# Block-sparse attention: the products with the values in three runs per group of heads instead of five

**Trace summary.** The page is one execution under the profiler, slowest core; times in us unless marked ns, Lnnn a source line. Parts: engine busy times, 40 slices in busy tenths (PEclk is TensorE's granted clock), DMA queues, the critical chain, the costliest instruction groups (busy, mean ns, idle before and its releaser), DMA issues. The chain is left out here.

```text
span 1368.4 us, 34733 instructions
## 1 busy us (share of the span) xinstructions
PE 1282.7 (94%) x11332; PEld 1070.0 (78%) x11332; DVE 1022.2 (75%) x2073; ACT 758.5 (55%) x1138; POOL 653.6 (48%) x729
## 2 busy tenths in 40 slices
PE   6989769999999999999999976899999999999997
PEld 5877657777777777777777754798898889899886
DVE  4975346666666666666766624999999999999996
ACT  3333214565655556565655653666666666666663
POOL 9257112222221122222211005898888888888874
PEclk9999886999999999999999996999999999999999
DMA  7999998788888888888888224222222223222200
GB/s 244 314 315 317 261 274 105 112 121 119 120 118 114 124 123 112 118 121 117 119 119 114 49 89 93 48 74 69 62 70 70 62 67 73 63 62 71 65 32 28
DMA packets 182529, 162.38 MB, mean 119 GB/s; under 512 B 86608, under 2 KB 154832, under 8 KB 176336
## 3 DMA queue, kind: packets, MB, share of 16 engines
q1 hardware_dynamic: 182480, 161.75, 58.7%
HBM read 90.18 MB, written 61.54 MB: 111 GB/s over the span
## 5 line engine op out<-in xcount | busy, mean ns | idle before, releaser
L868 ACT ACTIVATE at_prob<-at_exp_ps 128x1024 f32<-128x1024 f32 x320 | 310.5, 1022 | 191.4 <-PE at_exp_ps L701 191.4
L924 DVE TENSOR_REDUCE at_mx<-at_max_ps 128x2 f32<-128x384 f32 x480 | 248.8, 550 | 115.0 <-PE at_max_ps L686 113.0
L205 POOL CAST at_qs<-at_q_in 64x2048 fp32r<-64x2048 f32 x64 | 121.1, 1892 | 444.8 <-PE at_exp_ps L701 404.1
L701 PE MATMUL at_exp_ps<-at_qs,at_ks 128*128 128x128 f32 (+2 forms) x1056 | 208.0, 336 | 1.9 <-DMA at_qs<-at_m_lo 1.9
L686 PEld LDWEIGHTS at_max_ps<-at_ks,at_qs 128*128 128x128 f32 x992 | 153.4, 197 | 60.2 <-issue 22.9
L718 PE MATMUL at_o_ps<-at_prob,at_vals 128*17 128x64 f32 (+3 forms) x4608 | 199.8, 286 | 0.0
L686 PE MATMUL at_max_ps<-at_ks,at_qs 128*128 128x192 f32 (+1 forms) x992 | 188.5, 297 | 11.6 <-PEq L243 9.2
L701 PEld LDWEIGHTS at_exp_ps<-at_qs,at_ks 128*128 128x128 f32 x1056 | 154.3, 196 | 14.7 <-DMA at_qs<-at_m_lo 2.2
L718 PEld LDWEIGHTS at_o_ps<-at_prob,at_vals 128*17 128x17 f32 x4608 | 123.4, 98 | 47.4 <-issue 20.0
L1137 PE MATMUL fi_gu_ps<-wide,fi_ax_hi 128*128 128x512 f32 (+1 forms) x384 | 144.9, 377 | 1.8 <-DVE fi_h L1323 1.8
L1241 ACT ACTIVATE fi_hs<-fi_hn 128x704 f32<-128x704 f32 x64 | 50.8, 794 | 171.1 <-DVE fi_hn L1345 171.1
(11 more groups left out here) (137 smaller groups left out, 2790.0 us busy)
## 6 DMA issues: line engine op xcount, KB each, us to landing
parts<-wide SPq DMA_DIRECT2D x64, 512.0 KB, 5.4
at_q_in<-parts SPq DMA_DIRECT2D x192, 128.0 KB, 8.0
at_ks<-parts SPq DMA_DIRECT2D x192, 128.0 KB, 4.8
v_scr<-pr_v_out SPq DMA_DIRECT2D x32, 272.0 KB, 6.6
at_vals<-v_scr SPq DMA_DIRECT2D x64, 136.0 KB, 7.9
fi_x_kept<-fi_x SPq DMA_DIRECT2D x64, 136.0 KB, 2.1
pr_x_in<-in_L_attn_x_dram SPq DMA_DIRECT2D x16, 512.0 KB, 7.1
attn_scr<-at_attn SPq DMA_DIRECT2D x64, 128.0 KB, 6.3
```

The source lines that it names most:

```text
L205: pool.tensor_copy(heads.qs[buf][rows, :, j], heads.q_in[buf][rows].rearrange("p (b i) -> p b i", i=BLK)).then_inc(heads.q_spread, 1)
L701: return pe.matmul(exp_ps[u % 2][:, at:at + n * P], k[:, t * P:(t + 1) * P], q[:, first:first + n].rearrange("p b j i -> p (b j i)"), star ...
L868: act.activation(prob[:, u], exp_ps[u % 2][:], ACT.Exp, scale=SCALE).then_inc(exp_done, 1)
L924: dve.tensor_reduce(mx[buf][:, 2 * w + 1:2 * w + 3], max_ps[v % 2][:, 0:2 * WIN].rearrange("p (i k) -> p i k", i=2), AX.X, ALU.max).then_i ...
```

**Old kernel.**

| | us |
|---|---|
| time, median of 3 (1377.94 to 1381.85) | 1378.79 |
| the profiled execution | 1370.48 |
| its span | 1368.4 |
| PE busy in the span | 1282.7 (94%) |
| DVE busy in the span | 1022.2 (75%) |
| ACT busy in the span | 758.5 (55%) |

**Task.**

```python
q, k, v = ...                          # (B, H, N, 16), blocks of 64: qb, kb, vb
att0 = einsum('bhqd,bhkd->bhqk', qb[:, :, 0], k) * scale       # block 0 of queries sees every key
out0 = softmax(att0) @ v
# block i > 0 of queries sees the key blocks i-1, i, i+1
att = einsum('bhnqd,bhnwkd->bhnqwk', qb[:, :, 1:], kw) * scale
outw = einsum('bhnqwk,bhnwkd->bhnqd', softmax(att), vw)
x = layernorm(x + concat(out0, outw) @ Wo + bo)
...                                    # feed-forward part, second layer norm
```

**Modification.** Two calls move inside the loop body of TensorE. `values_first(g, buf, turn, 0)` goes from behind the turning of the previous group's output to just ahead of `values_first(g, buf, turn, 1)`. The windows 1 and 2 go from behind maxima units 2 and 3 to just ahead of windows 3 and 4. With `values_tail` of the group before, a group then has three runs of products with the values. No instruction is added or removed, the order of maxima, scores and transposes among themselves stays, and the other engines' programs stay.

```diff
@@ -819,12 +819,11 @@
                 max_next(14, 16)
                 if has_prev:
                     turn_values(g - 1, 1)
-                values_first(g, buf, turn, 0)
-
                 max_next(16, 18)
                 exp_unit(g, buf, 4)
                 exp_unit(g, buf, 5)
                 max_next(18, 20)
+                values_first(g, buf, turn, 0)
                 values_first(g, buf, turn, 1)
                 values_edge(g, buf, 0)
 
@@ -834,13 +833,12 @@
                 exp_unit(g, buf, 6)
                 exp_unit(g, buf, 7)
                 max_over_next(2, 4)
-                values_window(g, buf, 1)
-                values_window(g, buf, 2)
-
                 max_over_next(4, 6)
                 exp_unit(g, buf, 8)
                 exp_unit(g, buf, 9)
                 max_over_next(6, 8)
+                values_window(g, buf, 1)
+                values_window(g, buf, 2)
                 values_window(g, buf, 3)
                 values_window(g, buf, 4, 0, 2, last_=True)
```

**Outcome.** New time over old: 1.0162, so slower.

The changed kernel takes 1402.40 us (median of 4, 1399.20 to 1403.83) against 1378.56 us before (median of 4): ratio 1.0162, 95% interval 1.0140 to 1.0184. It is slower by 23.8 us.

The account below looks back on a forecast made before the run. TensorE was taken to set the pace in attention, its two maxima buffers coming free only at VectorE's pace. A net loss of 0.9 us times 27 groups gave 24 us: 1379 + 24 = 1403 us, range 1391 to 1413.

Parts of the forecast that it names:

- The step for the first half: First half of a group: last maxima unit waits for VectorE's division and two reductions; joined values runs end 0.65 us later.
- The step for the second half: Second half of a group: sixth maxima unit needs the fourth reduction behind the split; the products' run ends 0.3 us later.
- The loss per group: On the path that sets the end, each attention group loses about 0.9 us, already net of the saved starts.
- The term for the saved starts: TensorE's runs of products: two of five starts fall away, saving 0.2 to 0.3 us per group.
- groups at a lower granted clock lose less: Among 32 attention groups, those with slower TensorE but unslowed VectorE lose less, as do first and last; 27 were counted.
- One reading: TensorE in attention: it never stands between 400 and 630 us, while VectorE works 157 of 230 us.
- The rival forecast: VectorE starts reductions earlier and keeps up; only saved starts remain, 32 times 0.25 us, for 1371 us; chance of faster 0.07.

**Why the time went up, and why the prediction was right.**

**The main cause.** The maxima units of TensorE use two buffers, and nearly every buffer is given back by a reduction of 0.55 to 0.69 us on VectorE. The moved products, about 1 us in each half of the group, were the time in which VectorE caught up. With the products gathered at the end of each half, TensorE ran through its maxima units faster than the reductions, stood for them, and did the products afterwards. A group takes 18.91 us instead of 18.15, and 28 steady groups make 21.1 of the 23.8 us. With the reductions shortened (64 of 192 columns, 128 of 512), and so the maxima taken over a part of the keys, the order of before and the changed order took 1354.38 and 1354.49 us, so the loss is VectorE's pace and not the long runs themselves. Each move alone made the kernel slower: that of the first half to 1394.20 us, that of the windows to 1386.11 us, against 1376.96 us.

**The step for the first half held.** The forecast said that the last maxima unit of the first half (unit 19; they are counted from 0) waits until VectorE has done its division and two more reductions, and so starts at 309.3 us in the time of the trace before. In the changed trace the unit starts 0.06 us after the second of these reductions has ended, and 2.76 us after the output's turning, which is 309.18 in that time. Forecast were 0.65 us of loss, measured 0.54.

**The step for the second half held.** The sixth maxima unit of the second half was to wait for the fourth reduction. It starts 0.06 us after that has ended (514.42 and 514.36 us). Forecast were 0.3 us, measured 0.22.

**The loss per group was sized too high, by 0.14 us.** The forecast added up to about 0.9 us; measured are 0.76. In the first half the gathered products start at 309.61 us in the time of the trace before, where 309.75 were reckoned. In the second half they take 1.71 us, where 1.8 were reckoned.

**The term for the saved starts was sized too low.** The forecast said 0.2 to 0.3 us a group for two of five starts of a run of products. With short reductions, from start to start, the first half's two runs took 1.00 and 1.22 us apart and 2.11 us together, the second half's 0.99 and 0.78 us apart and 1.64 us together: 0.11 and 0.13 us saved. Between the turned output and what follows it went 0.17 us more. That is 0.41 us a group. In the changed kernel the 0.17 us do not move the end: TensorE waits there for VectorE in any case, 0.39 us (0.75 us from the turned output to the maxima, where 0.36 would do). The Trainium skill, "TensorEngine Tiling (Array Packing)", Key Properties, says that a change of tiling mode drains TensorE; these 0.11 to 0.13 us for each run taken away agree with it, though no run here parts a drain from what else the start of a run costs.

**The loss outside the steady groups was left out, and that the total fits is partly luck.** 0.9 us times 27 gave 24 us; measured are 0.76 us in 28 steady groups and 2.7 us elsewhere. So a loss per group that was too high and a rest that was put at nothing offset each other, and the forecast came within 1 us. That groups at a lower granted clock lose less was not shown: the stretch up to the fourth split of the maxima ends at 274.4 to 284.8 us in the profiles of all orders, and only one profile of each exists. How the 2.7 us arise stays open; with short reductions too the changed order lost about 2 us outside these groups.

**One reading was wrong.** The forecast took "busy 230 of 230 us" to mean that TensorE never stood before. It did: the weight loads of the kernel before waited 19.0 us for reductions between 280 and 780 us, and with short reductions in the unchanged order a group took 17.53 us instead of 18.15, 0.62 us less. The sum did not suffer, since it compared the places of rows in time and not busy times. The account can be read from the two halves of a group, from the turned output to the turned maxima and from there to the next group's first scores: 4.77 and 6.31 us before, 5.31 and 6.53 us in the changed kernel, 4.68 and 5.77 us with short reductions in the unchanged order, nearly without waits. It is about 0.63 us of waits a group before (4.77 + 6.31 - 4.68 - 5.77); about 1.8 us after, if the 0.41 us saved are taken off (5.31 + 6.53 - 4.68 - 5.77 + 0.41); so waits grew by 1.2 us and savings gave back 0.41, which leaves the 0.76.

**The rival forecast fell.** That VectorE would keep up, for 1371 us, needed it to start its reductions earlier. It did so only a little: reduction 16 starts 1.69 us after the output's turning instead of 2.04 us. Then there is no more room, since VectorE runs in an unbroken chain from reduction 14 to 17 with the division in it. Putting the division behind the chain gave back 0.29 us a group (1394.35 us in all); the other 0.6 us of waits in the first half, ahead of units 16 and 17, stayed.

**ScalarE was no cause here.** In the waits of the weight loads of the changed kernel between 280 and 780 us it is not named. With short reductions in the changed order it holds about 0.1 us a group.

**What to carry to other kernels.**

Work that stands between the uses of a pair of buffers is not in the way: it is the time in which the other engine gives them back. Before gathering it into one run to save the switches (0.13 and 0.28 us here), count the other engine's chain from start to start, product to reduction to the next use of the buffer, and compare it with what stays between the uses. Here the reductions of 0.55 us each needed more than was left between them, and each group lost 0.76 us. Where both engines share one fixed order, look at what else stands in the other engine's chain, as the division did here: put behind the reductions, it gave back 0.29 us of the 0.76.

**What the hardware showed that was not expected.**

- A PE row that is busy for the whole of a stretch held 3% of waits (0.62 of 18.15 us a group): 400.00 of 400 us with 4869 matmuls, and 400.00 of 400 us with 5059 once the reductions were short. Distances between starts, the count of instructions and the waits of the weight loads show it.
- Going from the f32 transposes to the products in the quadrants took 0.53 us from start to start, and to the maxima 0.36 us, read where the reductions were short: 0.17 us at the entry of the run, besides the 0.11 to 0.13 us inside and behind it. From maxima into products no such step shows (0.51 us from four maxima matmuls to what follows in either case).
- Reductions of 0.29 us, about half the length, still left TensorE 0.24 us of wait for a buffer where two pairs of maxima units stand back to back. The first matmul of unit 2 started at 506.08 us, the reduction 0.40 us later, and unit 4 at 506.83, 0.35 us after the start of the reduction: the way from the matmul over the reduction to the next matmul has a part that does not shrink with the reduction.
